# First pair of a Strassen-like matmul: x's sums between the turned weight blocks, another order on GpSimd, half the residual earlier

### What is the reference?

```python
w = weight[adapter_ids]
x = x + jnp.einsum('bsi,boi->bso', x, w)
mask = (jnp.arange(T)[None, :] < length[:, None]).astype(x.dtype)
y = jnp.einsum('bet,bt->be', x, mask) / length.astype(x.dtype)[:, None]
yc = conv1d(y, conv_w, padding=2)          # 5 taps along e
x = x + x * sigmoid(yc)[:, :, None]
```

### What was edited?

In the first pair alone:
- VectorE: the turns of chunk 0's block weights stand between the sums S1, S3, S2 and S4 instead of behind all four. The last turn of chunk 1's blocks comes behind the low part of S1 and the add of cl22. The first half of T1 moves ahead of the add of cl21, and the low part of P5's first unit ahead of T1's second half. The low parts of x for P6 (S2) and P7 (S3) come later.
- ScalarE rounds A12 (P2's x) ahead of the last C unit, and the remaining x parts in another order among the weights.
- GpSimd computes P2's low x part ahead of the last C unit's low part, and P4's low x part behind the weight units of P2 and P1.
- SyncE loads half 1 of the first residual ahead of the last block weight piece of chunk 1.

In all other pairs the order is what it was (`make_s32` is only split in two).

```diff
--- before.py
+++ after.py
@@ -340,11 +340,11 @@
             def load_w(n, c, g, z, adapter):
                 load(("w", n, c, g, z), w_v[bass.ds(adapter, 1), PAIRS * (n % PAIRS) + c, z, g])
 
-            def load_residual(b, p):
+            def load_residual(b, p, halves=(1, 0)):
                 if b == 0 and p == 1:
 
                     sp.wait_ge(band_steps, BAND_STEPS)
-                for h in (1, 0):
+                for h in halves:
                     if b > 0:
                         sp.wait_ge(stored[p][h], b * 16)
                     sp.dma_start(x1[:, 2 * h:2 * h + 2, p * PAIR_COLS:(p + 1) * PAIR_COLS],
@@ -375,9 +375,12 @@
                 b, p = n // PAIRS, n % PAIRS
                 for g in range(2 if n > 0 else 1):
                     for z in range(ZS):
+                        if n == 0 and z == ZS - 1:
+
+                            load_residual(0, 0, (1,))
                         load_w(n, 1, g, z, adapter)
                 if p == 0:
-                    load_residual(b, 0)
+                    load_residual(b, 0, (1, 0) if b > 0 else (0,))
                 if n == 1:
                     load_residual(b, 1)
                 if p == PAIRS - 1 and n + 1 < N:
@@ -470,7 +473,7 @@
                     nc.vector.transpose(to[:, t].rearrange("p (c b) -> p c b", b=BLK), loaded[:, :, t]
                                         ).then_inc(turned if t else first_turned, 1)
 
-            def turn_blocks(n, c):
+            def turn_blocks(n, c, parts=range(ZS)):
 
                 if n > 0:
                     dve.wait_ge(lo_pool, pool_los(n - 1, ("P", 4, 1) if c == 1 else ("P", 6, 1) if n > 1 else ("P", 3, 1)))
@@ -478,7 +481,7 @@
                 elif c == 1:
 
                     dve.wait_ge(lo_pool, pool_los(0, ("C", 1, 3)))
-                for z in range(ZS):
+                for z in parts:
                     turn(("w", n, c, 0, z),
                          wblk[:, 2 * c:2 * c + 2].rearrange("p s j o -> p (s j) o")[:, :, z * P:(z + 1) * P])
 
@@ -532,10 +535,12 @@
                 dve.wait_ge(turned, turns("x", b, 0, ZS - 1))
                 sum_x(b, "S1", A21, A22, ALU.add)
 
-            def make_s32(b):
+            def make_s3(b):
                 if b > 0:
                     dve.wait_ge(unit_used, used(PAIRS * b - 1, ("P", 7, 1)))
                 sum_x(b, "S3", A11, A21, ALU.subtract)
+
+            def make_s2(b):
 
                 dve.wait_ge(s_made, sums_made(b, "S3"))
                 sum_x(b, "S2", S1, A11, ALU.subtract)
@@ -737,24 +742,28 @@
             for z in range(ZS):
                 turn_block_x(0, z)
             make_s1(0)
-            make_s32(0)
+            turn_blocks(0, 0, (0,))
+            make_s3(0)
+            turn_blocks(0, 0, (1,))
+            make_s2(0)
+            turn_blocks(0, 0, (2, 3))
             make_s4(0)
-            turn_blocks(0, 0)
-            turn_blocks(0, 1)
+            turn_blocks(0, 1, (0, 1, 2))
             lo_x5(0)
             add_cl22(0)
-            lo_x(0, 6, S2)
+            turn_blocks(0, 1, (3,))
+            make_t1(0, 0)
             add_cl21(0)
-            make_t1(0, 0)
+            lo_w(0, ("P", 5, 0))
+            make_t1(0, 1)
             add_g11(0)
-            make_t1(0, 1)
-            lo_w(0, ("P", 5, 0))
             make_t2(0, 0)
             lo_w(0, ("P", 5, 1))
             add_s1(0)
-            lo_x(0, 7, S3)
+            lo_x(0, 6, S2)
             make_t2(0, 1)
             lo_w(0, ("P", 6, 0))
+            lo_x(0, 7, S3)
             lo_w(0, ("P", 6, 1))
             lo_x(0, 3, S4)
             add_e1(0)
@@ -781,7 +790,8 @@
                 turn_blocks(n, 1)
                 if p == 0:
                     lo_plain_x(b, 3)
-                    make_s32(b)
+                    make_s3(b)
+                    make_s2(b)
                     make_s4(b)
                 turn_plain(n, 1)
                 if p == 0:
@@ -991,22 +1001,25 @@
             round_plain_x(0, 3)
             for c in range(2):
                 for u in range(2, 4):
+                    if (c, u) == (1, 3):
+                        round_x2(0)
                     round_w(0, ("C", c, u))
-            round_x2(0)
             round_x1(0)
             round_x4(0)
-            round_w(0, ("P", 2, 0))
-            round_x5(0)
-            round_w(0, ("P", 2, 1))
-            round_x6(0)
-            for r in (1, 5, 6, 3, 7, 4):
+            for r in (2, 1):
                 for v in range(2):
                     round_w(0, ("P", r, v))
-                    if (r, v) == (1, 0):
-                        round_x7(0)
-                if r == 1:
-                    round_x3(0)
-                elif r == 7:
+                    if (r, v) == (2, 1):
+                        round_x5(0)
+            round_w(0, ("P", 5, 0))
+            round_w(0, ("P", 5, 1))
+            round_x6(0)
+            round_x7(0)
+            round_x3(0)
+            for r in (6, 3, 7, 4):
+                for v in range(2):
+                    round_w(0, ("P", r, v))
+                if r == 7:
                     row_sum(0, 0, (0, 1), "s1")
 
             for n in range(1, N):
@@ -1148,10 +1161,16 @@
                     lo_w(n, u)
                     if n == 0 and 0 < j <= TAPS:
                         prepare_band(j - 1)
+                    if n == 0 and j == 6:
+                        lo_x(b, 2, A12)
                 if n == 0:
-                    for r, source in ((2, A12), (1, A11), (4, A22)):
-                        lo_x(b, r, source)
-                    for r in (2, 1, 3, 4):
+                    lo_x(b, 1, A11)
+                    for v in range(2):
+                        lo_w(n, ("P", 2, v))
+                    for v in range(2):
+                        lo_w(n, ("P", 1, v))
+                    lo_x(b, 4, A22)
+                    for r in (3, 4):
                         for v in range(2):
                             lo_w(n, ("P", r, v))
                     continue
```

### Where does the old version spend its time?

The page is one execution under the profiler, slowest core; times in us unless marked ns, Lnnn a source line. Parts: engine busy times, 40 slices in busy tenths (PEclk is TensorE's granted clock), DMA queues, the critical chain, the costliest instruction groups (busy, mean ns, idle before and its releaser), DMA issues.

```text
span 1346.9 us, 18373 instructions
## 1 busy us (share of the span) xinstructions
PE 1328.1 (99%) x5832; PEld 1091.4 (81%) x5832; DVE 1097.2 (81%) x898; ACT 587.3 (44%) x716; POOL 887.1 (66%) x580
## 2 busy tenths in 40 slices
PE   9899999999999999999999999999999999999997
PEld 6678888888888888888888888888888888888885
DVE  5998999769987599866998669985799759997565
ACT  3334355433554245533355333553335433454333
POOL 6954677637767477674686746776486754967446
PEclk9999999999999999999999999999999999999999
DMA  9949767955779467793787928689287792877403
GB/s 216 239 91 249 175 178 229 218 127 127 191 225 227 108 156 200 210 234 77 179 226 200 220 63 200 202 219 221 62 198 208 214 216 68 184 222 213 98 0 125
DMA packets 214531, 236.15 MB, mean 175 GB/s; under 512 B 34210, under 2 KB 198050, under 8 KB 214434
## 3 DMA queue, kind: packets, MB, share of 16 engines
q1 hardware_dynamic: 196930, 202.46, 64.0%
q10 hardware_dynamic: 17504, 32.52, 6.8%
HBM read 201.33 MB, written 33.55 MB: 174 GB/s over the span
## 4 chain that ended last, share of the span: by engine, by line
PE 86%; DVE 5%; POOL 4%; DMA 2%; issue 2%; SPq 0%; POOLq 0%; ACTq 0%; ACT 0%; DVEq 0%
PE psum L1205 15%; PE psum L1207 15%; PE psum L1214 15%; PE psum L1263 13%; PE psum L1271 13%; PE psum L1265 13%; POOL ring_lo L1130 3%; DMA raw<-weight 2%; DVE wblk L555 1%; DVE xs L459 1%; DVE x L589 1%; DVE ring_lo L550 1%; POOL xs L1139 1%; DVE wcl L459 0%; DVE wblk L459 0%
## 5 line engine op out<-in xcount | busy, mean ns | idle before, releaser
L1130 POOL TENSOR_TENSOR ring_lo<-wcl,ring_hi 128x512 fp32r<-128x512 f32 x248 | 357.0, 1464 | 366.6 <-ACT ring_hi L874 357.6
L1130 POOL TENSOR_TENSOR ring_lo<-wblk,ring_hi 128x512 fp32r<-128x512 f32 x260 | 430.7, 1684 | 81.8 <-ACT ring_hi L874 81.8
L874 ACT CAST ring_hi<-wblk 128x1024 fp32r<-128x1024 f32 x226 | 237.5, 1054 | 373.8 <-PE psum L1271 180.1
L1205 PE MATMUL psum<-ring_hi,xc_hi 128*128 128x512 f32 x1016 | 396.7, 390 | 0.4 <-DVE xc_lo L509 0.3
L1207 PE MATMUL psum<-ring_hi,xc_lo 128*128 128x512 f32 x1016 | 395.4, 389 | 0.0
L1263 PE MATMUL psum<-ring_hi,xs 128*128 128x512 f32 x880 | 344.3, 391 | 1.4 <-ACT ring_hi L874 1.4
L1265 PE MATMUL psum<-ring_hi,xs 128*128 128x512 f32 x880 | 343.4, 390 | 0.0
L1214 PE MATMUL psum<-ring_lo,xc_hi 128*128 128x512 f32 x1016 | 253.6, 389 | 0.2 <-POOL ring_lo L1130 0.2
L589 DVE TENSOR_TENSOR x<-psum,x 128x1024 f32<-128x1024 f32 x144 | 171.7, 1208 | 86.0 <-PE psum L1271 76.4
L1271 PE MATMUL psum<-ring_lo,xs 128*128 128x512 f32 x880 | 236.9, 391 | 4.3 <-POOL ring_lo L1130 4.0
L874 ACT CAST ring_hi<-wcl 128x1024 fp32r<-128x1024 f32 x123 | 129.0, 1051 | 256.3 <-PE psum L1214 139.6
(11 more groups left out here) (83 smaller groups left out, 660.7 us busy)
## 6 DMA issues: line engine op xcount, KB each, us to landing
raw<-weight SPq DMA_DIRECT2D x1008, 128.0 KB, 4.0
x<-x SPq DMA_DIRECT2D x32, 1024.0 KB, 6.2
raw<-x SPq DMA_DIRECT2D x248, 128.0 KB, 4.2
out<-x ACTq DMA_DIRECT2D x28, 1024.0 KB, 5.9
raw<-weight ACTq DMA_DIRECT2D x16, 128.0 KB, 7.3
out<-x SPq DMA_DIRECT2D x4, 512.0 KB, 3.2
out<-x SPq DMA_DIRECT2D x4, 384.0 KB, 3.5
raw<-x ACTq DMA_DIRECT2D x8, 128.0 KB, 6.8
```

Source lines behind the costliest of these rows:

```text
L874: nc.scalar.copy(hi_at(n, u), unit_source(n, u)).then_inc(hi_ready, 1)
L1130: last = nc.gpsimd.tensor_tensor(lo_at(n, u)[:, half], unit_source(n, u)[:, half], hi_at(n, u)[:, half].bitcast(F32), ALU.subtract)
L1205: nc.tensor.matmul(acc, xc_hi[:, 2 * w + k, rows], hi, start=first(t) and k == 0, stop=False, skip_group_check=True)
```

### How fast was the old version?

| | kernel before |
|---|---|
| median of 3 runs | 1348.41 us |
| profiled execution's own time | 1348.72 us |
| its span | 1346.9 us |
| PE busy | 1328.1 us (99%) |
| DVE busy | 1097.2 us (81%) |
| POOL busy | 887.1 us (66%) |
| ACT busy | 587.3 us (44%) |
| DMA | 236.15 MB, mean 175 GB/s |

### What was predicted before the run?

The prediction took TensorE, fed by other engines in the first pair, as the bound; 2.9 us from an earlier low part plus 0.5 from the clock, less 0.2, gave a 3.2 us gain: 1345.2 us, range 1343.0 to 1347.2.

### Faster or slower?

About level: a run takes 0.13% more time than it did.

Over 20 runs each, the changed kernel took 1350.97 us (median; 1349.92 to 1351.97) and the kernel before 1349.27 us (1347.78 to 1351.08). The ratio is 1.0013, 95% interval [1.0007, 1.0019]: slower by about 1.7 us, or 0.13%, where a gain of 3.2 us was forecast. The profiled execution took 1349.92 us, its span 1348.1 us. Total busy times hardly move, so what follows is about who waits.

A forecast was written before the change was run, and what follows sets the result against it.

The forecast's parts named there:

- TensorE bounds the kernel and does not get back what it loses in the first pair: Whole kernel: TensorE is busy nearly everywhere, and what it loses in the first pair it never gets back.
- The 1.43 us wait for the first block unit goes: TensorE behind the plain units: last turn of the first block near 53 us instead of 55.3, so the wait should go.
- the sum: First pair: 2.9 us plus 0.5 us, less 0.2 for tighter spots, giving 3.2 us gained.
- just in time: Last plain unit's low part on GpSimd, behind x2's: about 1.2 us to spare, enough with turns mixed in.
- P2's first low part near 59 us: GpSimd, first block unit: low weight part ends near 59 us instead of 61.9, 2.9 us earlier.
- The half clock softened, 0.5 us: TensorE behind its early waits: shorter idle time softens the half clock, about 0.5 us more gained.
- The residual and the last weight piece arrive in time: Loads before the first difference: residual near 61 us, last weight piece near 63, before it is needed.
- VectorE's chain starts 3 us earlier, with nearly the same operations: VectorE's differences and low parts in the first pair: start about 3 us earlier, nearly the same operations.
- The term of 2.9 us: First block's low part on GpSimd ends 2.9 us earlier; x4's low part (2.5 us) goes behind four weight units.
- The stated path to a slower kernel: Residual delays first difference over 3 us, x2's low part delays last plain unit, clock low longer: about 1351 us; slower 0.04.

### Why was the prediction wrong?

**The main cause.** The change won 4.1 us in the first half of the first pair's block products and lost 5.9 us behind it. The first loss, 3.9 us, undid the gain; the second, 2.0 us, made the kernel slower than before. In both, VectorE's operations with two SBUF inputs and GpSimd's operations shut each other out; that made 2.0 of the 3.9 us (P6 began at 77.15 us instead of 79.14 with x4's low part cut) and all of the second loss. First, GpSimd's low part of x4 was moved to 68.7 us, just where VectorE computes P5's first low part and T1's second half, on which TensorE waits next. Each took 2.31 us instead of 1.2; TensorE then waited 1.77 us, and up to P6 it ran at the pace of VectorE's and ScalarE's work, in which T1 ended only 0.2 us earlier than before, and into which the change had moved x6's low part and three roundings of x. These are behind what was lost up to P6 beyond the 2.0 us; how much each costs was not measured apart. Second, in VectorE's new order x7's low part stands between the two low parts of P6, so that two such operations instead of one were left when GpSimd began P3's low parts; its first piece took 3.53 us instead of 1.39, and TensorE waited 2.57 us for P3's low parts where it had waited 0.69. With x4's low part cut to almost nothing the ratio to the kernel before was 0.9997; with x7's low part moved away and adds that read PSUM put between VectorE's operations it was 1.0001; with both 0.9988 [0.9979, 0.9997], against 1.0013 for the change as made.

**TensorE bounds the kernel and does not get back what it loses in the first pair: right in the main.** It was 1.8 us behind at P7 (93.68 against 91.91 us), and the medians differ by 1.7 us (1350.97 against 1349.27), the two profiled spans by 1.2 us.

**The 1.43 us wait for the first block unit goes: right in itself, worthless in the sum.** The turns between the sums made the rounding early, but P2 began at 56.33 us against 56.44. The low part of the last plain unit, behind x2's on GpSimd now, came 1.25 us late. It was forecast "just in time", on the reading that GpSimd pieces are short beside turns. With turns and sums alternating they were not: the two pieces of the plain unit ahead took 4.5 us, x2's 3.6 us, the last unit's 3.5 us, against 2.5 us for two pieces next to nothing but turns.

**P2's first low part near 59 us: right** (59.35 against 61.88 us before, 2.5 us earlier; 2.9 forecast).

**The half clock softened, 0.5 us: undersized.** With waits of 1.25 and 1.03 us instead of 1.43 and 3.32, the granted clock stayed at its full level, 2.4 GHz, from 56 to 68 us, where before it was 1.2 GHz from 64 to 68 us, and the lead grew from 2.5 us to 4.6 us at the start of P1 (63.87 against 68.49 us). Up to there more was won than forecast.

**The residual and the last weight piece arrive in time: right.** The add that needs the residual ran at 60.6 us, the last piece was turned at 62.7, and T1's first half then still waited 1.49 us for GpSimd.

**VectorE's chain starts 3 us earlier, with nearly the same operations: this is the step that failed.** T1, the first difference of weight blocks, did start 3.5 us earlier with its first half (65.39 against 68.85 us), but its second half ended only 0.2 us earlier (73.33 against 73.56). Between them stand an add and P5's low part; that low part and the second half fell on x4. The term of 2.9 us, most of it x4's low part (2.5 us) put behind the weight units, took GpSimd's work as moved off the path. It moved to another place on it: with x4 back in its old place T1's second half ended at 73.60 us, nearly the same, and the ratio was 1.0015. Nor were the operations nearly the same: between T1's second half and P6's first low part there are as many, but x6's low part and an add stand there for x7's and P5's first low part, and x7's then stands ahead of x3's, where GpSimd comes for P3. Moving two adds ahead, into idle time, made this chain shorter by one operation: with the 1.77 us wait unchanged TensorE took 3.84 us instead of 4.63 from P5's second unit to P6, and the ratio was 1.0002, whose interval overlaps that of the change. And x6's low part, done at 66.36 us before, now ends at 79.00, and P6 starts on it at 79.14: with x4's low part cut TensorE waited 1.16 us for it there. What that move costs by itself no run shows.

**What was not looked at.** The sum stopped at the start of T1. GpSimd's low parts of P3 wait for ScalarE's roundings, these for T2's second half on VectorE, and what the low parts cost depends on which operations of VectorE stand beside them. All of the 5.9 us were lost behind the last step that was added up, 2.0 of them behind P6. The stated path to a slower kernel (late residual, clock low for longer) was not the one it took.

By the Trainium skill, page "SBUF — State Buffer", section "SBUF: two separate sides", a VectorE operation with two SBUF inputs and a GpSimd operation that reads SBUF share a port pair as an exclusive lock, held for the whole instruction, and the loser blocks. The traces agree that they exclude each other: 1.2 us alone and 2.31 us beside GpSimd for VectorE, and back to 1.24 us once GpSimd's piece was cut. Its section "Who interferes with whom" says that a VectorE instruction with at most one SBUF input, outside the modes that use two ports, does not contend; the adds, with one input in PSUM, took 1.21 us beside GpSimd as well.

### What carries over to other kernels?

Moving GpSimd work with SBUF inputs off one wait is only a gain if VectorE does no two-input work on the path where it lands; list both engines' operations side by side around the new place, not only at the old one. A lead on the bounding engine is worth what is left of it at the last point where another engine's chain sets its pace, so the sum has to be carried to there. Where GpSimd must get its share, an operation that reads PSUM put between VectorE's two-input operations lets it in: in the changed kernel the piece that was shut out went through beside such an add. And work that no one waits for yet, as x6's low part, is best left where its engine waits in any case.

### What did the runs show of the hardware that was not expected?

- A GpSimd piece of 1.3 us can be shut out for two VectorE operations in a row: it took 3.53 us in the changed kernel and with x4's low part put back, 3.52 with it cut. It had begun 0.02 or 0.03 us ahead of the first of the two, and had been waiting for 1.2 us when the second began, so neither the earlier start in the record nor the wait gave it the turn. With the two adds early it began 0.02 us ahead as well and was shut out by one operation only (2.38 us). In the kernel before it began 0.15 us ahead and went first (1.39 us). What decides it is not shown by these few cases.
- Where the two alternate, a GpSimd piece takes 2.26 us (the last three of 8.17 us in the kernel with the adds between) and VectorE's operations stay at 1.22 us.
- A wait of 1.77 us on TensorE was followed by 3.4 us at half the clock in the changed kernel; waits of 1.77 and 1.78 us in two others by none, and the time to the next landmark did not follow the clock.
